# The scan's product with C on GpSimd, with u*B in PSUM and four state buffers

**Profile.** One profiled execution on the slowest core, in us unless ns is written; L12 is line 12 of the kernel. 1 busy time (PEld: TensorE's weight loads), 2 busy tenths in 40 slices (PEclk: granted clock), 3 DMA queues, 4 the chain that ended last, 5 costly groups with the idle time before them and its releaser, 6 DMA issues.

```text
span 388.1 us, 4768 instructions; the slowest of 8 cores (379.1 to 388.1 us)
## 1 busy us (share of the span) xinstructions
PE 307.1 (79%) x1758; PEld 221.4 (57%) x1758; DVE 253.9 (65%) x424; ACT 166.7 (43%) x333; POOL 26.0 (7%) x34
## 2 busy tenths in 40 slices
PE   4488518653577679589587898996899999989997
PEld 4366304221225356255355575674788978878997
DVE  2351369999988999989978556167345411476662
ACT  1016915754141342257026313713757332397660
POOL 0142000000000300200001103002000010200000
PEclk9869866699756899779869899998599999999999
DMA  6699624424341122202000000000024020004220
GB/s 186 190 302 324 148 67 81 87 70 88 72 79 31 52 70 60 60 30 61 0 2 2 2 0 2 0 2 0 0 87 139 2 61 2 1 10 150 67 85 23
DMA packets 15855, 26.13 MB, mean 67 GB/s; under 512 B 1812, under 2 KB 12480, under 8 KB 15832
## 3 DMA queue, kind: packets, MB, share of 16 engines
q1 hardware_dynamic: 15832, 25.82, 25.1%
HBM read 25.12 MB, written 0.51 MB: 66 GB/s over the span
## 4 chain that ended last, share of the span: by engine, by line
PE 47%; DVE 28%; issue 10%; DMA 7%; ACT 5%; SPq 1%; POOL 0%; DVEq 0%; ACTq 0%
DVE ring L1079 12%; PE P L507 12%; PE P L512 5%; PE P L513 4%; DVE ring L1084 4%; PE P L572 4%; DVE ring L1071 3%; DVE mf L1127 2%; DMA state_rows<-xd 2%; DMA bc<-state_rows 2%; PE P L709 2%; PE P L733 2%; PE P L734 2%; PE P L732 2%; PE P L711 2%
## 5 line engine op out<-in xcount | busy, mean ns | idle before, releaser
L572 PE MATMUL P<-ring,ident 128*128 128x423 f32 x128 | 68.0, 664 | 40.4 <-DVE ring L1084 40.4
L742 ACT ACTIVATE abar<-dt,negA 128x282 f32<-128x282 f32 x96 | 43.6, 521 | 67.2 <-DVE ring L1079 55.2
L572 PEld LDWEIGHTS P<-ring,ident 128*128 128x128 f32 x128 | 26.7, 228 | 71.9 <-DVE ring L1084 55.4
L1079 DVE TENSOR_TENSOR_SCAN ring<-abar,ring 128x852 f32<-128x852 f32 x32 | 61.4, 1922 | 0.0
L1071 DVE TENSOR_TENSOR ring<-zu,bc 128x846 f32<-128x846 f32 x32 | 32.6, 1023 | 7.1 <-DMA bc<-state_rows 7.1
L1084 DVE TENSOR_TENSOR ring<-ring,bc 128x846 f32<-128x846 f32 x32 | 33.0, 1031 | 0.1
L742 ACT ACTIVATE ge<-P,vec 128x282 f32<-128x282 f32 x48 | 24.2, 511 | 20.6 <-PE P L713 20.3
L1183 POOL TENSOR_TENSOR sm<-sm,half 128x6 f32<-128x6 f32 (+1 forms) x8 | 10.2, 1280 | 261.1 <-DVE sm L890 143.5
L507 PE MATMUL P<-ew,ge 128*128 128x192 f32 (+1 forms) x144 | 25.3, 329 | 0.1
L507 PEld LDWEIGHTS P<-ew,ge 128*128 128x128 f32 (+1 forms) x144 | 20.3, 161 | 3.6 <-issue 1.0
L1127 DVE TENSOR_REDUCE mf<-P 71x6 f32<-71x846 f32 (+1 forms) x16 | 15.7, 1028 | 9.0 <-PE P L621 9.0
(11 more groups left out here) (186 smaller groups left out, 618.7 us busy)
## 6 DMA issues: line engine op xcount, KB each, us to landing
bc<-state_rows SPq DMA_DIRECT2D x32, 282.0 KB, 3.7
ew<-in_ew SPq DMA_DIRECT2D x6, 768.0 KB, 4.4
ew<-in_ew SPq DMA_DIRECT2D x6, 576.0 KB, 3.9
w_mw<-in_mw SPq DMA_DIRECT2D x1, 768.0 KB
pT<-in_cw SPq DMA_DIRECT2D x2, 288.0 KB, 3.8
w_mw<-in_mw SPq DMA_DIRECT2D x1, 576.0 KB
w_wgf<-in_wgf SPq DMA_DIRECT2D x1, 512.0 KB, 5.0
w_wup<-in_wup SPq DMA_DIRECT2D x1, 512.0 KB, 6.2
```

The lines of the kernel that those rows point to most:

```text
L572: last = mm(P[:, bank + i, 0:YW], ident[:, :], h[:, YW // L * i:YW // L * (i + 1), 1:LP], start=(k == 0), stop=(k == S - 1))
L742: return nc.scalar.activation(out_, in_, func, **kw)
L1079: T.tensor_tensor_scan(v, abar[:, j % NABAR, :], v, 0.0, ALU.mult, ALU.add).then_inc(s_h.sem, 1)
```

**Old kernel.**

| | us |
|---|---|
| median of 3 runs | 389.95 (389.28 to 390.64) |
| profiled execution, its time | 389.84 |
| its span on the slowest core (core 4) | 388.1 |
| spans of all cores | 379.1 to 388.1 |
| VectorE busy | 253.9 |
| TensorE busy | 307.1 |
| GpSimd busy | 26.0 |

**Computes.**

```python
A_bar = jnp.exp(dt[..., None] * A)
Bx = (dt * z)[..., None] * Bm[:, :, None, :]
def comb(e1, e2):
    a1, b1 = e1
    a2, b2 = e2
    return (a1 * a2, a2 * b1 + b2)
_, h = jax.lax.associative_scan(comb, (A_bar, Bx), axis=1)
y = jnp.einsum('blds,bls->bld', h, Cm) + D_skip * z
```

**Modification.** The product with C moves from VectorE's list to GpSimd's, where it waits for the scan of its state and, but for the last state of a group, for u\*B of the next state. u\*B goes into banks 2 and 3 of PSUM instead of the ring, so `bx` waits for the scan of the state before, and the scan writes its result into the ring, which has four buffers instead of three. The sums of both groups then use banks 0 and 1. The order of VectorE's list becomes `bx rec bx rec ...`, with A's other work at other places between B's states. Three small buffers (`combT`, `cs`, `gr`) move into the memory of the scans. No other computation changes.

```diff
-NABAR, NRING, NBC, NGE = 3, 3, 4, 2
+NABAR, NRING, NBC, NGE = 3, 4, 4, 2
+BXB = 2
...
             self.sums[g] = bank
+            self.at[ring] += GB
+            self.tenant[BXB:BXB + GB] = [("bx", g, 0)] * GB
...
     DVE_: in_order(
-        "A.conv B.conv A.norm A.scale A.x1 B.norm B.x1 B.scale A.z*3 B.z A.dtend B.z*2 A.bx*2 A.rec A.bx A.hc "
...
+        "A.conv B.conv A.norm A.scale A.x1 B.norm B.x1 B.scale A.z*3 B.z A.dtend B.z*2 A.bx A.rec A.bx A.rec A.bx "
...
+        "A.bx A.rec A.bx A.rec A.bx A.rec A.bx A.rec B.dtend B.bx A.y B.rec B.bx A.wout*3 B.rec B.bx A.norm "
+        "A.scale B.rec B.bx B.rec B.bx B.rec B.bx A.gu B.rec B.bx A.gu*2 B.rec B.bx A.gu A.dn B.rec B.bx A.dn*2 "
+        "B.rec B.bx A.norm A.x3 A.scale B.rec B.bx B.rec B.bx A.qp*3 B.rec B.bx B.rec B.bx B.rec B.bx A.S B.rec "
+        "B.bx A.S*7 B.rec A.pl B.y A.w1 A.pl B.wout A.w1 B.wout*2 B.norm B.scale A.sum B.gu*4 B.dn A.sum B.dn*2 "
...
     POOL_: in_order(
-        "A.norm B.norm A.setup*2 A.norm*2 B.norm*2 A.x5 A.norm B.x5 B.norm")}
+        "A.norm B.norm A.setup*2 A.hc*16 B.hc*2 A.norm B.hc*7 A.norm B.hc*7 B.norm*2 A.x5 A.norm B.x5 B.norm")}
...
+        def bx_in_psum():
+
+            return P[:, BXB:BXB + 2, :].rearrange("p k n -> p (k n)")[:, 0:NPAD]
...
-                    if j >= NRING:
-                        dve.wait_ge(s_add.sem, j - NRING + 1)
-                    T.tensor_tensor(padded(ring[:, j % NRING, :]), toks(zu[g][:, :, :]), b_or_c(j, 0), ALU.mult
-                                    ).then_inc(s_bx.sem, 1)
+                    if j:
+                        dve.wait_ge(s_h.sem, j)
+                    T.tensor_tensor(padded(bx_in_psum()),
+                                    toks(zu[g][:, :, :]), b_or_c(j, 0), ALU.mult).then_inc(s_bx.sem, 1)
                 elif kind == "rec":
...
-                    v = ring[:, j % NRING, :]
-                    T.tensor_tensor_scan(v, abar[:, j % NABAR, :], v, 0.0, ALU.mult, ALU.add).then_inc(s_h.sem, 1)
-                elif kind == "hc":
-                    j = S * g + k
-                    dve.wait_ge(s_h.sem, j + 1)
-                    v = padded(ring[:, j % NRING, :])
-                    T.tensor_tensor(v, v, b_or_c(j, 1), ALU.mult).then_inc(s_hc.sem, 1)
+                    if j >= NRING:
+                        dve.wait_ge(s_add.sem, j - NRING + 1)
+                    T.tensor_tensor_scan(ring[:, j % NRING, :], abar[:, j % NABAR, :], bx_in_psum(), 0.0, ALU.mult, ALU.add
+                                         ).then_inc(s_h.sem, 1)
...
+                elif kind == "hc":
+
+                    j = S * g + k
+                    pool.wait_ge(s_h.sem, j + 1)
+                    if k < S - 1:
+                        pool.wait_ge(s_bx.sem, j + 2)
+                    v = padded(ring[:, j % NRING, :])
+                    Q.tensor_tensor(v, v, b_or_c(j, 1), ALU.mult).then_inc(s_hc.sem, 1)
```

More of the change, by code:

```diff
@@ L174 @@
-        "B.gl*3 A.eo B.b2*3 B.w2 B.gl*4 B.eo B.w1 B.eo B.gl*2 B.eo B.gl*3 B.w1 B.eo B.gl B.eo B.gl*2 B.eo B.w2 "
-        "B.gl*5 B.eo B.gl B.w2 B.eo*5"),
+        "A.conv B.conv A.norm A.scale A.x1 B.norm B.x1 B.scale A.z*3 B.z A.dtend B.z*2 A.bx A.rec A.bx A.rec A.bx "
+        "A.rec A.bx A.rec A.bx A.rec A.bx A.rec A.bx A.rec A.bx A.rec A.bx A.rec A.bx A.rec A.bx A.rec A.bx A.rec "
+        "A.bx A.rec A.bx A.rec A.bx A.rec A.bx A.rec B.dtend B.bx A.y B.rec B.bx A.wout*3 B.rec B.bx A.norm "
@@ new lines @@
+        "A.scale B.rec B.bx B.rec B.bx B.rec B.bx A.gu B.rec B.bx A.gu*2 B.rec B.bx A.gu A.dn B.rec B.bx A.dn*2 "
+        "B.rec B.bx A.norm A.x3 A.scale B.rec B.bx B.rec B.bx A.qp*3 B.rec B.bx B.rec B.bx B.rec B.bx A.S B.rec "
+        "B.bx A.S*7 B.rec A.pl B.y A.w1 A.pl B.wout A.w1 B.wout*2 B.norm B.scale A.sum B.gu*4 B.dn A.sum B.dn*2 "
+        "B.norm A.ow*3 B.scale B.x3 B.qp*3 B.S*4 A.m2 B.S*2 A.m2 B.S*2 A.m2 A.norm B.pl A.scale A.xs A.gate A.top "
+        "A.cbt A.b2*3 B.sum B.pl A.w1 A.eo*3 A.w1 B.sum A.eo*2 B.ow*3 A.eo B.m2*3 B.norm A.eo B.scale A.eo*2 B.xs "
@@ L176 @@
+        "A.eo B.gate B.w2 A.eo B.top B.gl*3 B.cbt B.gl*3 A.eo B.b2*3 B.w2 B.gl*4 B.eo B.w1 B.eo B.gl*2 B.eo "
+        "B.gl*3 B.w1 B.eo B.gl B.eo B.gl*2 B.eo B.w2 B.gl*5 B.eo B.gl B.w2 B.eo*5"),
     POOL_: in_order(
-        "A.norm B.norm A.setup*2 A.norm*2 B.norm*2 A.x5 A.norm B.x5 B.norm")}
+        "A.norm B.norm A.setup*2 A.hc*16 B.hc*2 A.norm B.hc*7 A.norm B.hc*7 B.norm*2 A.x5 A.norm B.x5 B.norm")}
 PLACES = place_banks()
@@ L210, in pieces @@
         done += step
-MEMSETS = 15
+MEMSETS = 16
 TOKEN_LOADS = sum(len(list(pieces(L * b, NP))) + len(list(pieces(L * b + NP, NTXT))) for b in range(GB))
@@ L274, in early_fusion_program @@
         g1 = pT[:, 0:2 * MM, :].rearrange("p (m b) l -> p m (b l)", m=MM)
-        cs = sb("cs", 128, MC, L)
         cxT = sb("cxT", 128, MC, N)
@@ L278, in early_fusion_program @@
         ge = sb("ge", 128, NGE, MM, N)
-        combT = sb("combT", NEXP, N)
         stats = sbs("stats", 128, NT, 6)
@@ L284, in early_fusion_program @@
         gs = sb("gs", 128, 5, NT * NEXP)
-        gr = sb("gr", 128, 2, NT, NEXP * NEXP)
         gm = sb("gm", 128, 3, NT)
@@ L301, in early_fusion_program @@
         parts = [("ge_hi", NGE, (MM, N), F32R), ("second_hi", 2, (MM, E), F32R), ("first_hi", 2, (2, HID), F32R),
-                 ("x_hi", G, (2, N), F32R), ("x_lo", G, (2, N), F32R), ("twice", G, (NT, 128), F32), ("x_all", G, (N,), F32)]
+                 ("x_hi", G, (2, N), F32R), ("x_lo", G, (2, N), F32R), ("twice", G, (NT, 128), F32), ("x_all", G, (N,), F32),
+                 ("combT", 1, (N,), F32), ("cs", 1, (MC, L), F32), ("gr", 1, (2, NT, NEXP * NEXP), F32)]
         later, o = {}, aligned(scans_at)
@@ L309, in early_fusion_program @@
         assert o <= scans_end
-        ge_hi, second_hi, first_hi, x_hi, x_lo, twice, x_all = (later[n] for n, _, _, _ in parts)
+        ge_hi, second_hi, first_hi, x_hi, x_lo, twice, x_all = (later[n] for n, _, _, _ in parts[:-3])
+        combT, cs, gr = later["combT"][0][0:NEXP, :], later["cs"][0], later["gr"][0]
         first_lo, second_lo = ([at(aligned(ew_at) + 4 * EW * slot + 4 * o, f"{name}_{slot}", 128, *shape) for slot in range(2)]
@@ L403, in padded, with b_or_c @@
             return slot.rearrange("p (m b l) -> p m b l", m=MD, b=GB)[:, :, :, 1:LP]
+        def bx_in_psum():
+            return P[:, BXB:BXB + 2, :].rearrange("p k n -> p (k n)")[:, 0:NPAD]
+        def b_or_c(j, part):
+            row = bc[:, j % NBC, part * N:part * N + N]
+            return tok(row).unsqueeze(1).to_broadcast([128, MD, GB, L])
         def expert(x):
@@ L493, in bank_of @@
                         pe.wait_ge(e_y.sem, e_y.at(g))
+                    elif kind == "bx":
+                        pe.wait_ge(s_h.sem, s_h.at(g))
                     elif kind == "tr":
@@ L916, in plus_psum @@
                                 ).then_inc(evac.sem, 1)
-            def b_or_c(j, part):
-                row = bc[:, j % NBC, part * N:part * N + N]
-                return tok(row).unsqueeze(1).to_broadcast([128, MD, GB, L])
             def per_token(v):
@@ L966, in _ @@
                 T.memset(v, 1.0).then_inc(s_memset.sem, 1)
+            zeros += [bx_in_psum().rearrange("p (a l) -> p a l", l=LP)[:, :, 0:1]]
             for v in zeros:
```

**Outcome.** Change in run time: -2.8%.

The changed kernel takes 379.51 us (377.91 to 380.50, 4 runs) against 390.22 us (389.28 to 390.64, 4 runs): ratio 0.9719, 95% interval 0.9687 to 0.9751, or 10.7 us less. All ratios here leave out executions in which the cores of one die ran at a lower granted clock than the others, while the medians of the experiments take in all executions.

A forecast was written before the change was run, and what follows sets the result against it. The prediction took VectorE to set the pace in the first pass and to be busy nearly throughout the second. First pass -7 us, second pass -7 us and pass ends +2 us made -12 us: 378 us, range 369 to 389 us.

The forecast's parts named there:

- a step of 3.25 us instead of 3.72: First pass of the scan: if product and next u*B exclude each other, 1.01 + 2.0 + about 0.2 us; 15 steps, -7 us.
- The mis-sized term: GpSimd's product of 846 elements: about 2.0 us, pro rata to 2.6 us, from a 192-element operation of 593 ns.
- The strict turn: With one PSUM tile, u*B and scan wait for each other: a step at least 1.01 + 1.92 us, about 3.1 with two handovers.
- Exclusion: GpSimd's product and the next u*B on VectorE might exclude each other, making the step 3.25 us; no row showed it.
- The strongest way to a slower kernel: GpSimd's product keeps VectorE out, scan included: step 4.9 us, 32 steps cost 38 us more, 428 us; slower overall given 0.15.
- I count half, -7 us: Second pass: up to 15 us of products leave VectorE, half counted as gain because of queued norm roots and other chains.
- The reason given: Second pass: the norms' roots queue on GpSimd behind a product with VectorE waiting; one reason for counting half of 15 us.
- The ends of the passes: At the end of each pass a 2.0 us product stands in the chain for one of 1.03: +2 us in all.

**Why the prediction was right.**

Forecast were 378 us (369 to 389) and a gain of 12 us; measured were 379.5 us and 10.7 us. The parts did not all come out: the first pass gained more than forecast, the second less, so the total is nearer than its terms.

**Main cause, shown.** The product with C, 1.03 us of VectorE for each of 32 states, left the engine that set the pace (in the first pass of the kernel before, VectorE was busy 55.11 of 55.18 us). With everything else of the change kept and the products put back on VectorE, the kernel took about 400 us, 10 us more than before the change; with GpSimd doing those of the first group alone it took 387.8 us, and with all 379.5 us. Within the changed arrangement the move is thus worth some 12 us in the first pass and 8.3 us in the second, and what it needs (u\*B in PSUM, scan and u\*B strictly in turn, the new order) costs some 10 us of that. Which of these costs how much was not tested.

**First pass: mechanism right, size low.** The pass runs from the first scan of the first group to its last, 15 steps. The forecast was a step of 3.25 us instead of 3.72, so -7 us. The step became 3.12 us and the pass 8.4 us shorter (55.18 to 46.75), on every core. The mis-sized term is the GpSimd product: taken as 2.0 us, from a 192-element operation of 0.593 us of which 0.2 us was assumed to be fixed, it took 1.83 us (by these two times about 0.23 us is fixed, an estimate), so that it was over before the next u\*B and did not stick out of the scan. The strict turn, forecast as two handovers in a step of 3.1 us, came out so: VectorE starts u\*B 0.10 us after the scan's end and the scan 0.03 us after u\*B's. That costs about 0.3 us a step, since in the kernel before each of these operations started 0.08 us before the end of the one ahead.

**Exclusion: forecast as possible, shown, and avoided by the kernel's arrangement.** The forecast of 3.25 us a step took it that a product and the next u\*B could exclude each other. They do: when GpSimd's product no longer waited for the next state's u\*B and started beside it, u\*B took 2.71 us beside the product's 1.83, the step 4.77 us, the kernel 425.3 us. With u\*B written to SBUF, where the scan too reads two operands from there, the step was 4.48 us and the kernel 409.7 us. The Trainium skill ("SBUF — State Buffer", section "SBUF: two separate sides") says that a VectorE operation with two SBUF inputs and a GpSimd operation that reads SBUF hold a shared port pair in turn, each for its whole length. The traces agree: in each of these steps the one that started first shows its own time, 1.83 or 1.93 us, and the other ends 0.90 us (u\*B, 1.05 us otherwise) or 1.63 us (product, 1.83 us otherwise) after it.

The strongest way to a slower kernel, a product that keeps even the scan out (4.9 us a step, 428 us), did not occur: scan and product ran together at 1.93 and 1.83 us, because the scan reads u\*B from PSUM. The two kernels just named, each with one of the two precautions taken away, come near it.

**Second pass: "I count half, -7 us" was too much.** From the start of the first group's last scan to the addition of the second group's sums to y, the ends of both passes included (forecast at +2 us), the slowest core gained 4.1 us (95.05 to 90.94), where the forecast comes to 5 us. By the medians of the eight cores it is only 2.0 us (92.5 to 90.5). The 95.05 us go in part with a low granted clock of TensorE: in this stretch of the kernel before it was 0.80 on this core, and 0.87 on the three cores that took 90.6 us. The clock alone does not make the gain: with the second group's products on VectorE the changed order took 99.4 to 100.8 us on the eight cores, at clocks from 0.72 to 0.88.

The reason given, norm roots that queue on GpSimd behind a product, is not what the runs showed: VectorE waited 1.0 and 1.4 us for two roots, and just as long with no product of that pass on GpSimd, since in the new order nothing stands between a norm and the operation that needs its root. The product did hold up the roots in a smaller way: two small operations that prepare them on VectorE, each beside a product, took 0.74 instead of 0.16 us and 0.63 instead of 0.17 us. What happened, by VectorE's busy and idle time in that pass (core 4):

| products of the second pass on | order and u\*B | length | busy | idle |
|---|---|---|---|---|
| VectorE | before | 95.05 | 87.56 | 7.5 |
| VectorE | changed | 99.37 | 89.16 | 10.2 |
| GpSimd | changed | 90.94 | 75.92 | 15.0 |

The changed order and u\*B cost 4.3 us on this core (7.3 us by the medians, 92.5 to 99.8); the move takes 13.2 us of busy time away and gives 4.8 us of it back as idle time, for the most part in waits for the first group's FFN gate (2.5 us in all) and a longer one for the last sum (5.2 us instead of 3.6).

**The ends of the passes: forecast +2 us, because a product of 2.0 us stands in the chain for one of 1.03; not borne out.** From the start of the first group's last scan to its addition to y it is 1.7 us shorter on core 4 (8.15 to 6.43 us). Of that 1.5 us is the last sum on TensorE, 1.69 us instead of 3.19: the granted clock around it was 0.50 (1.2 GHz) on this core before and 1.00 (2.4 GHz) after, and on core 5 of the kernel before, at 1.00, the stretch took 6.70 us. The rest, 0.3 us, is that the product no longer stands behind the next group's u on VectorE. At the end of the second group it is 2.0 us longer (6.00 to 8.01 us), but not by the product, which ended 1.90 us after the scan's end, against 1.87 before. TensorE, busy without a wait from 185.23 us on with the sum before (3.19 us) and score work, began the last sum only at 189.58, 1.71 us after its product's end.

**What to carry to other kernels.**

Moving an elementwise operation from a pace-setting VectorE to a slower GpSimd pays if it fits, in time, under a VectorE operation with at most one operand in SBUF; put an operand in PSUM to make one, and release the GpSimd operation by the start of that operation rather than by its own input. Price what the arrangement itself costs (here 10 us, found by putting only the moved operation back), and where the engine shares its pass with another chain, expect that chain's waits in place of a part of the freed time. Compare a stretch on all cores before calling its gain: here the slowest core showed 4.1 us in the second pass where the median was 2.0.

**What the hardware showed.**

- A VectorE operation with two inputs in SBUF and the GpSimd product do not share: started 0.02 us after the product, u\*B ended 0.90 us after the product's end (2.71 us instead of 1.05), and the profile shows that wait as its duration, not as idle time. A product of 3.45 us, where it takes 1.83 beside a scan from PSUM, holds such a wait.
- Small operations are caught too. Beside a product, in the changed kernel, a multiplication of 128x846 elements with both inputs in SBUF (L1070) took 2.55 us instead of the 1.04 it took at the same place before; the product that it met ended only at 105.65. (The view shows two products as one line of 4.43 us, 0.77 more than twice 1.83; L1067, which ran on VectorE when the second one started and also has two inputs in SBUF, is the likely cause.) And a tensor_scalar of 128x3 elements (L910), with one tensor input, took 0.63 us instead of 0.17, until the product beside it was over.

```profile
101.22 4.43 POOL L1208 TENSOR_TENSOR ring<-ring,bc 128x846 f32<-128x846 f32 x2 [1.29 <-DVE P L1078]
102.96 1.01 DVE L1067 SCALAR_TENSOR_TENSOR dt<-dt,gf 128x846 f32<-128x846 f32 x1
...
104.00 2.55 DVE L1070 TENSOR_TENSOR zu<-zu,dt 128x846 f32<-128x846 f32 x1
...
150.43 1.82 POOL L1208 TENSOR_TENSOR ring<-ring,bc 128x846 f32<-128x846 f32 x1 [1.67 <-DVE P L1078]
...
151.65 0.63 DVE L910 TENSOR_SCALAR sm<-mv 128x3 f32<-128x3 f32 x1
```

- TensorE's granted clock in the first pass was 0.78 with its sums 3.72 us apart and 0.89 with them 3.12 us apart (means over the stretch). TensorE was not the limit there: core 5 of the kernel before had 0.63 and took 55.17 us for the pass, core 4 with 0.78 took 55.18.
